# Fewer changes of TensorE's tile shape in a ViT tower kernel, with every turn reordered

**Profile.** One profiled execution on the slowest core, in us unless ns is written; L12 is line 12 of the kernel. 1 busy time (PEld: TensorE's weight loads), 2 busy tenths in 40 slices (PEclk: granted clock), 3 DMA queues, 4 the chain that ended last, 5 costly groups with the idle time before them and its releaser, 6 DMA issues.

```text
span 245.5 us, 8909 instructions; the slowest of 8 cores (241.1 to 245.5 us)
## 1 busy us (share of the span) xinstructions
PE 230.0 (94%) x3071; PEld 179.8 (73%) x3071; DVE 189.1 (77%) x830; ACT 138.6 (56%) x568; POOL 99.9 (41%) x253
## 2 busy tenths in 40 slices
PE   8989999999999999999999999999999879899950
PEld 7667777787878878787877878787777668647950
DVE  6444769686978879696978879688998754996995
ACT  2014656657476666667577665777866725367110
POOL 2521434242555534344555433455545421700553
PEclk9999999999999999999999999999999999999995
DMA  5369940000000000000000000000000000000111
GB/s 109 87 165 257 295 121 4 4 3 0 3 5 3 3 4 0 4 4 4 3 1 4 3 3 1 3 4 4 4 3 5 0 0 3 0 0 0 47 43 53
DMA packets 9946, 7.72 MB, mean 31 GB/s; under 512 B 1419, under 2 KB 8511, under 8 KB 9902
## 3 DMA queue, kind: packets, MB, share of 16 engines
q1 hardware_dynamic: 9648, 6.78, 10.3%
q10 hardware_dynamic: 254, 0.37, 0.6%
HBM read 6.30 MB, written 0.85 MB: 29 GB/s over the span
## 4 chain that ended last, share of the span: by engine, by line
PE 83%; DVE 6%; issue 4%; POOL 4%; ACT 1%; DVEq 0%; POOLq 0%; ACTq 0%
PE bank L1245 6%; PE bank L1246 5%; PE bank L1198 4%; PE bank L1461 4%; PE bank L1177 4%; PE bank L1405 4%; PE bank L1348 4%; PE bank L1211 4%; PE bank L1285 3%; PE bank L1421 3%; PE bank L1473 3%; PE bank L1219 3%; PE bank L1225 3%; PE bank L1297 2%; PE bank L1298 2%
## 5 line engine op out<-in xcount | busy, mean ns | idle before, releaser
L685 POOL TENSOR_SCALAR var1e<-mv 128x2 f32<-128x2 f32 (+1 forms) x13 | 2.5, 192 | 47.0 <-DVE mv L901 47.0
L828 DVE TENSOR_TENSOR newblk<-bank,masks 128x64 f32<-128x64 f32 (+1 forms) x52 | 10.6, 219 | 10.2 <-PE bank L1177 9.4
L1245 PE MATMUL bank<-SA,xs 128*128 128x256 f32 x50 | 17.1, 426 | 0.0
L1177 PEld LDWEIGHTS bank<-Yd,Bm 32*32 32x32 f32 x800 | 10.8, 105 | 8.2 <-issue 6.5
L672 POOL TENSOR_TENSOR expo<-euler,logit 128x4 f32<-128x4 f32 x13 | 13.2, 1017 | 8.6 <-ACT logit L488 8.6
L1246 PE MATMUL bank<-SB,xs 128*128 128x256 f32 x50 | 15.8, 399 | 0.0
L1177 PE MATMUL bank<-Yd,Bm 32*32 32x32 f32 x800 | 15.2, 195 | 0.1
L436 ACT COPY Zn<-bank 128x128 f32<-128x128 f32 x25 | 6.6, 265 | 15.0 <-PE bank L1225 15.0
L648 POOL COPY xs<-xs 128x3 f32<-128x3 f32 x12 | 2.3, 189 | 30.4 <-ACT xs L471 30.4
L1065 DVE TENSOR_TENSOR_SCAN decay<-bank,ident 128x128 f32<-128x128 f32 x25 | 9.3, 410 | 6.9 <-PE bank L1398 6.7
L1198 PE MATMUL bank<-Xd,newblk 32*32 32x32 f32 x800 | 14.3, 195 | 0.0
(11 more groups left out here) (225 smaller groups left out, 770.0 us busy)
## 6 DMA issues: line engine op xcount, KB each, us to landing
tv<-in_L_ffn_tv_W_dram SPq DMA_DIRECT2D x16, 256.0 KB
out_dram<-y SPq DMA_DIRECT2D x3, 256.0 KB, 2.3
xt<-in_x_dram SPq DMA_DIRECT2D x1, 331.5 KB
rhs_all<-in_projections_dram ACTq DMA_DIRECT2D x1, 257.0 KB
w1nat<-in_L_ffn_W_dram SPq DMA_DIRECT2D x1, 256.0 KB
w2nat<-in_L_ffn_W_dram SPq DMA_DIRECT2D x1, 256.0 KB
xt<-in_x_dram SPq DMA_DIRECT2D x1, 204.0 KB
cwA<-in_taps_dram SPq DMA_DIRECT2D x2, 96.0 KB
```

The costliest lines, as they stand in the source:

```text
L828: nc.vector.tensor_tensor(newblk[k][:, 0:n, :], split(blk, n, SUB), masks32[:, MASKED.index(k), :].unsqueeze(1).broadcast_to([D, n, SUB]), ...
L1177: ins = mm(blk[sub(r), b], Bm[s % 3][sub(r), b, sub(r)], Yd[s % 3][sub(r), b, :], start=True, stop=True)
L1245: mm(t, xs[f % 2][:, now:now + C], SA[:, 0:256], start=True, stop=False)
```

**Old kernel.**

| | us |
|---|---|
| median of 3 runs (lowest to highest) | 247.38 (246.69 to 248.06) |
| profiled execution: span of its slowest core | 245.5 |
| spans of its eight cores | 241.1 to 245.5 |
| busy over the span: PE, DVE, ACT, POOL | 230.0, 189.1, 138.6, 99.9 |

**Computes.**

```python
emb = patches @ W.T + b                      # 48 pixels -> 128, class token in front
x = layernorm(h)
q, k = l2norm(silu(conv4(x @ Wq.T))), l2norm(silu(conv4(x @ Wk.T)))
v = silu(conv4(x @ Wv.T))
alpha, beta, gate = sigmoid(x @ Wa.T), sigmoid(x @ Wb.T), silu(x @ Wg.T)
for t in tokens:                             # state S is 128 x 128
    S = alpha[t] * (S - beta[t] * outer(S @ k[t], k[t])) + beta[t] * outer(v[t], k[t])
    o[t] = S @ q[t]
h = h + (rmsnorm0(o) * gate) @ Wo.T
g = mean(relu(x2 @ gfc1.T) @ gfc2.T)         # x2 = layernorm(h); over all tokens
h = h + layernorm(x2 + relu(x2 @ W1m.T) @ W2m.T)   # W1m, W2m = W + sum_e g[e] * tv[e]
```

**Modification.** The small-shape products of PE are made full or moved together. The embedding reads partitions 0 to 114 of `xt`, whose lower 64 are zeroed (one memset on DVE, three on POOL; the small tensors go to a new tile `few_rows`). The gates read all of `xs` and `SA`. The products of level 6 use all 128 rows, with zeros where nothing is wanted; `N6` has 66 columns, 64 of them used in its 128 rows, so that the tile is wider than 64. The decay uses 32 x 32 products: one for each quarter of the row, with the first column of the identity, and four with `top_ones`, whose first row is one. And the bodies of PE, DVE, ACT and POOL have their instructions in another order.

```diff
+N6_COLUMNS = 2 * SUB + 2
+        few_rows = sb("few_rows", [HALF_ROWS, 2176])
+        top_ones = sb("top_ones", [SUB, SUB])
-        N6 = sb("N6", [D, G, 2 * SUB])
+        N6 = sb("N6", [D, G, N6_COLUMNS])
...
+                if e == 0:
+                    for part in range(1, len(X_PARTS) - 1):
+                        nc.gpsimd.memset(xt[0:HALF_ROWS, x_columns(part)], 0.0).then_inc(x_zero, 1)
...
+            nc.vector.memset(xt[0:HALF_ROWS, x_columns(0)], 0.0).then_inc(x_zero, 1)
+            nc.vector.memset(N6[:, :, :], 0.0)
+            nc.vector.memset(top_ones[0:1, :], 1.0)
...
-                        ins = mm(blk[64:128, b], Bm[s % 3][0:64, b, 64:128], Y[0:64, b, :], start=True, stop=True)
+                        ins = mm(blk[:, b], Bm[s % 3][:, b, :], Y[:, b, :], start=True, stop=True)
...
-                        ins = mm(xps[0:64, b], N6[64:128, b, :], X[s % 2][64:128, b, 64:128], start=True, stop=True)
+                        ins = mm(xps[0:N6_COLUMNS, b], N6[:, b, :], X[s % 2][:, b, 64:128], start=True, stop=True)
...
-                        tr(graw_bank(i)[:, b:b + 1], decay[0:1, b, :], ident[0:1, 0:1])
-                        ins = tr(graw_bank(i)[:, G + b:G + b + 1], decay[0:1, b, C - 1:C].broadcast_to([1, D]), ident[0:1, 0:1])
+                        for r in range(SUBS):
+                            mm(graw_bank(i)[sub(r), b:b + 1], decay[0:SUB, b, sub(r)], ident[0:SUB, 0:1], start=True, stop=True)
+                    for r in range(SUBS):
+                        ins = mm(graw_bank(i)[sub(r), G:G + chunks(i)], top_ones[:, :], decay[0:SUB, 0:chunks(i), C - 1], start=True, stop=True)
...
-                        ins = mm(gate_bank(f)[:, at(b, GATES)], xs[f % 2][0:KX, now:now + C], SA[0:KX, 256:386], start=True, stop=True)
+                        ins = mm(gate_bank(f)[:, at(b, GATES)], xs[f % 2][:, now:now + C], SA[:, 256:386], start=True, stop=True)
...
-                        ins = mm(embed_bank[:, at(b)], xt[UP, e * G * C + b * C:e * G * C + (b + 1) * C], We[UP, :], start=True, stop=True)
+                        ins = mm(embed_bank[:, at(b)], xt[0:UP.stop, e * G * C + b * C:e * G * C + (b + 1) * C], We[0:UP.stop, :], start=True, stop=True)
...
                 if on(jj):
                     level_blocks(2, jj)
                 if on(c):
-                    level_blocks(5, c)
+                    level_update(4, c)
```

More of the change, by code:

```diff
@@ L450, in body @@
             def body(e, f, i, jj, c, h, m):
+                if on(m) and SECOND <= m * G < LATE:
+                    scale_second_half(m)
+                if on(c):
+                    output_squares(c * G)
                 if on(f):
@@ L471, in body @@
                     nc.scalar.copy(xs[e % 2][0:KX, 1:w + 1], xs[e % 2][UP, 0:w]).then_inc(xs_shifted, 1)
+                if on(c) and chunks(c) > 1:
+                    state_queries(c * G + 1)
+                if on(f):
+                    n = chunks(f)
+                    act.wait_ge(cdecay_ready, f + 1)
+                    need(act, dm_ps, (f - 3) * G)
+                    for b in range(n):
+                        ins = nc.scalar.activation(kd[f % 4][:, b, :], kvg[f % 5][:, b, 0:D], ACT.Copy, scale=cdecay[:, b, C - 1:C])
+                    ins.then_inc(kd_ready, 1)
+                if on(c) and chunks(c) > 1:
+                    corrections(c * G + 1)
+                if on(e):
+                    n = chunks(e)
+                    gates = split(gate_bank(e), n, GATES)
+                    act.wait_ge(gates_ps, e + 1)
+                    need(act, expo_ready, e)
+                    nc.scalar.mul(logit[:, :].rearrange("p (a b) -> p b a", a=2)[:, 0:n, :], gates[:, :, D:GATES], -1.0).then_inc(logit_ready, 1)
                 if on(jj):
@@ L554, in body @@
                     ins.then_inc(relu_ready, 1)
-                if on(f):
-                    n = chunks(f)
-                    act.wait_ge(cdecay_ready, f + 1)
-                    need(act, dm_ps, (f - 3) * G)
-                    for b in range(n):
-                        ins = nc.scalar.activation(kd[f % 4][:, b, :], kvg[f % 5][:, b, 0:D], ACT.Copy, scale=cdecay[:, b, C - 1:C])
-                    ins.then_inc(kd_ready, 1)
-                if on(c) and c < STEPS - 1:
-                    keep_ogT(c)
                 if on(e):
@@ L1066, in body @@
                     ins.then_inc(decay_ready, 1)
+                if on(c) and c < STEPS - 1:
+                    output_variance(c)
+                if on(m) and SECOND <= m * G < LATE:
+                    choose_half(m)
             turns(body)
@@ L1360, in body @@
                     ins.then_inc(qrows_ps, 1)
-                if on(h) and chunks(h) > 1:
-                    output_change(h * G + 1)
-                if on(jj):
-                    level_update(3, jj)
+                if on(f):
+                    pe.wait_ge(xs_shifted, f + 1)
+                    need(pe, gsl_ready, after_turns(f))
+                    if f == 0:
+                        pe.wait_ge(gate_kept, 1)
+                    for b in range(chunks(f)):
+                        now = HIST + 1 + b * C
+                        ins = mm(gate_bank(f)[:, at(b, GATES)], xs[f % 2][:, now:now + C], SA[:, 256:386], start=True, stop=True)
+                    ins.then_inc(gates_ps, 1)
                 if on(f):
@@ L1428, in body @@
                     ins.then_inc(kT_ps, 1)
+                if e == 0:
+                    transpose_weights()
+                    fold_weights()
+                if on(c):
+                    solve(c * G)
+                if on(m):
+                    n = chunks(m) * C
+                    if m >= STEPS - 2:
+                        keep_busy(BUSY[1])
+                    pe.wait_ge(hnT_ready, m + 1)
+                    mm(gf_bank(m)[:, 0:n], gfc1_T[:, :], flat(of_step(hnT_kept, m)), start=True, stop=True).then_inc(gf_ps, 1)
             turns(body)
```

352 lines of the change are left out of this document (162 added, 190 removed).

**Predicted.** PE was taken to bound the kernel at 14.02 us a turn. Terms of 22.7 us, less 1.8 for the DVE loop and 1.0 for the last turns, net 19.9: 227.5 us forecast, 8-in-10 range 223 to 233.5.

**Outcome.** The kernel now needs 5.6% less time.

| | before | after |
|---|---|---|
| time, median us | 247.32 (246.69 to 248.06) | 233.52 (233.06 to 233.75) |
| ratio | | 0.9435 (95% interval 0.9415 to 0.9455) |
| span of the profiled run, us | 245.5 (core 6) | 231.4 (core 2) |
| a full turn, us | 14.02 | 12.28 |
| turn 1's embedding, all cores, us | 16.1 to 19.3 | 17.3 to 20.1 |

What follows compares the result with a forecast made beforehand.

Steps and rivals of the forecast that it cites:

- The sum of 1.77 for a full turn: PE's gains in a full turn, 0.39 + 0.27 + 0.32 + 0.34 + 0.45, taking it from 14.02 to 12.25 us.
- The level-6 blocks: Beside the gates on PE: full-height blocks at 0.11 a pass, 0.44 in all; gates and blocks together gain 0.27.
- The decay: One-row transposes, 0.52 with shape changes, become 24 32x32 passes in an existing group, 0.18; gain 0.34 in 13 turns.
- six groups become five: PE's 32x32 groups: 1.90 before, 1.45 after with all five followed by transposes; gain 0.45 in turns 4 to 14.
- Rival 2: The decay's 24 passes run one behind another, 0.7 to 1.2 instead of 0.18; 234 to 240 us; chance 0.06.
- Level 6 by its stationary columns: Level-6 products on PE: 0.11 a block pass with 128 stationary columns, 0.06 an update pass with 66.
- The loop of 12.5 through DVE: Loop of PE and DVE work, 11.9 to 12.5 long; 12.5 a turn taken, costing 7 x 0.25 = 1.8 us.
- The start, "I count nothing": POOL's three memsets, up to 3.6 us, are covered by the folding of the weights; up to 1 us if not.
- The last turns, "a third of the 3 us of gain fall into other waits": Turns 14 to 16, where PE waits already: 1.0 us taken off the gain.
- rival 1: DVE or ACT waits stay in the full turns: turn of 13.1 us, 5 us more, 232 us; chance 0.20.
- rival 3: Level 6 and gates still count as small shapes and keep the 0.09 and 0.10; 8 less gain, 235; chance 0.04.
- rival 4: Slower: ACT delivers Zn over 2 us late, so DVE's turn passes 14.02; 249 us; chance 0.03.

Runs made afterwards that it cites:

- e9: Changed kernel with the level-6 blocks again one 64x64 product a chunk, not a full-array product; 233.18 us, ratio 0.9433.
- e1: Changed kernel with POOL's three memsets of xt moved behind the first 1/sigma (rstd1); 231.57 us, ratio 0.9363.
- e5: Changed kernel with DVE making the output variance (ovar) ahead of hn in the turns after the last embedding; 231.70 us, ratio 0.9359.
- e7: Kernel before the change with the new shapes, in its old order of work; 241.37 us, ratio 0.9755.
- e11: Changed kernel with late xt memsets, early ovar and eight idle-time PE products spread over waits in turns 15 to 17; 233.03 us, ratio 0.9398.

**Why the prediction was right in its middle and wrong at its ends.**

- **What bounds the kernel**: right for the full turns. PE is busy all the time, before and after.
- **The sum of 1.77 for a full turn**: right in total (12.25 forecast, 12.26 in the windows view, 12.28 as a mean of six turns), and by luck, since its errors cancel. The level-6 blocks took 0.10 a pass (0.11 taken) and the update 0.06 (0.06), but e9 shows that the blocks' new shape gains nothing. The embedding saves 0.29 and not 0.39, since its way into a small group stayed. The decay saves 0.10 as a shape. The order saves 0.80 where "six groups become five" had 0.45.
- **Rival 2, the decay's passes in series**: did not happen. 24 passes add 0.23 us to their group, 0.01 each, though one row group sends them all. The Trainium skill, "TensorE: Matmul & The Clock Gate", section "Part 3: Packing small matmuls — row/col tiling", lets a weight load overlap a product in flight only if the row group differs. This trace does not agree with it.
- **Level 6 by its stationary columns**: the blocks with 128 of them cost 0.10 a pass and the update with 66 costs 0.06, both with 64 moving columns. The Trainium skill, "TensorE: Matmul & The Clock Gate", section "LDWEIGHTS (loading the stationary operand)", prices a load by its columns, and the trace agrees.
- **The loop of 12.5 through DVE**: wrong. I took the long end of 11.9 to 12.5, and PE never waited: 1.3 us better than forecast in six turns. This luck covers a part of the misses at the ends.
- **The start, "I count nothing"**: this step failed. The memsets' own time was smaller than allowed (2.62 us against up to 3.6), and PE's use of POOL's result was covered. What was not looked at is what stands beside them on DVE: one subtraction took 1.50 instead of 0.29 us. e1 shows 1.9 us.
- **The last turns, "a third of the 3 us of gain fall into other waits"**: this is the step that made most of the error. By the prediction's own terms turns 14 to 16 hold 2.0 us of gain and not 3 (3 x 0.32, 3 x 0.09, 0.34 and 0.45). The stretch was forecast 2.8 us shorter and is 1.7 longer. e5 splits these 4.5 us. With ovar early and no fall of the clock the stretch takes 54.9 us, only 0.5 less than before, so 2.3 us of the forecast gain did not come even then. Turn 13 gives 1.0, turn 14, where DVE is 96% busy, takes 0.3 more, and turns 15 to 17 are not shorter than before; e7 shows the same for the shapes alone. The late ovar made the round through POOL 0.75 us longer in two turns. The other 1.5 us on core 2 are falls of the clock, and that the change brought these is not shown.
- **Rivals 1, 3 and 4**: none came, though the time of 233.5 is nearer to rival 1's 232 than to the forecast. A full turn has no wait of DVE that reaches PE, the price of leaving the full array is gone, and Zn was never late there.

What stays open: why the clock falls on one core and not on another with the same waits, what stopped core 4 of e11 for 1.2 us, and which load ends last at the start of a run.

**What to carry to other kernels.**

Read every stage with its own windows before a term is multiplied by the number of turns. In turns where the next engine is 96% busy, or where the chain runs through POOL, the gain of the engine that bounds the middle is worth nothing. A memset that is put on an idle POOL is not free: look at what runs beside it on DVE. When a change mixes new shapes with a new order, time both halves apart; here each gave somewhat under half of the turn's gain, 0.26 us came only with both, and one of the new shapes gave nothing. Compare cores that ran at the same pace, and check the pace by the spacing of equal passes.
